# A pair of experts as three tiles of 128 rows in place of four of 96

## The edit

A pair of experts lies as three tiles of 128 partitions: the first 128 slots of each expert, and a third tile with the last 64 slots of the one in partitions 0 to 63 and of the other in 64 to 127. The row load of a pair becomes three transfers of one row per packet. The transposes and the down matmuls of an expert take 128 and 64 rows; the third tile's results go to a PSUM bank of their own (two, in turn) and are copied behind the second expert. There is one scatter for each of the three tiles, and the counts on the semaphores follow. The level rows are worked out from a table of expert numbers that GpSimd writes once, earlier in the kernel.

```diff
+REST = CAP - P          # 64
+XS_LOADS = 16 * 3
+Z_PAIR = 16 * 3
...
-        xs_sb = flat_gu[0:SH, 0:XS].rearrange("p (a n s h) -> p a n s h", a=RING, n=2, s=2)
-        ys_sb = flat_gu[0:SH, XS:XS + 8 * H].rearrange("p (a n s h) -> p a n s h", a=2, n=2, s=2)
+        xs_sb = flat_gu[:, 0:XS].rearrange("p (a s h) -> p a s h", a=RING, s=3)
+        ys_sb = flat_gu[:, XS:XS + 6 * H].rearrange("p (a s h) -> p a s h", a=2, s=3)
...
+        rest_bank = [bank[4], bank[5]]
...
             def load_rows(p, a):
-                dma(xs_sb[:, a, :, :, :].rearrange("p n s h -> p n (s h)"), one(xs_pair, p), ld_xs[a])
+                dma(xs_sb[:, a, 0:2, :], one(xs_pair[:, 0:P, :, :], p), ld_xs[a])
+                for n in range(2):
+                    dma(xs_sb[n * REST:(n + 1) * REST, a, 2:3, :], one(xs_pair[:, P:CAP, n:n + 1, :], p), ld_xs[a])
...
+                    pool.iota(pair_exp[:, :, 0:2], pattern=[[2, PAIRS], [1, 2]], ...)
+                    for n in range(2):
+                        pool.iota(pair_exp[n * REST:(n + 1) * REST, :, 2], pattern=[[2, PAIRS]], base=n, ...)
...
-                for n in range(2):
-                    until(ys_ready, r * E1 + i * UN + 2 * a + n + 1, again)
-                    for h in range(2):
-                        pool.indirect_dma_start(z_dram, ...(ap=z_row[:, a, n, h:h + 1], axis=0),
-                                                ys_sb[:, a % 2, n, h, :], ...).then_inc(st_z[a % 2], 16)
+                for n in range(3):
+                    if n < 2:
+                        until(ys_ready, r * E1 + i * UN + 2 * a + n + 1, again)
+                    else:
+                        until(rest_ready, r * PAIRS + i * RING + a + 1, again)
+                    pool.indirect_dma_start(z_dram, ...(ap=z_row[:, a, n:n + 1], axis=0),
+                                            ys_sb[:, a % 2, n, :], ...).then_inc(st_z[a % 2], 16)
...
                 for k in range(KH):
-                    for h in range(2):
-                        ins = pe.transpose(bank[6 + n][:, k * CAP + h * SH:k * CAP + (h + 1) * SH],
-                                           xs_sb[:, a, n, h, 0:H]...[:, k, :], ident[0:SH, 0:SH])
+                    for h, at in enumerate((slice(0, P), slice(n * REST, (n + 1) * REST))):
+                        ins = pe.transpose(bank[6 + n][:, k * CAP + h * P:(k * CAP + P) if h == 0 else (k + 1) * CAP],
+                                           xs_sb[at, a, 2 if h else n, 0:H]...[:, k, :], ident[at, at])
...
-                for h in range(2):
-                    ins = pe.matmul(bank[2 + n][0:SH, h * H:(h + 1) * H], hid1[:, n, h * SH:(h + 1) * SH],
-                                    wd_sb[:, a, n, :], start=True, stop=True)
-                ins.then_inc(y1_done, 1)
+                pe.matmul(bank[2 + n][:, 0:H], hid1[:, n, 0:P], wd_sb[:, a, n, :], start=True, stop=True)
+                if warm and n == 0:
+                    if not (isinstance(r, int) and isinstance(i, int) and i * RING + u // 2 < 2):
+                        pe.wait_ge(rest_ready, r * PAIRS + i * RING + u // 2 - 1)
+                pe.matmul(rest_bank[u // 2 % 2][n * REST:(n + 1) * REST, 0:H], hid1[:, n, P:CAP], wd_sb[:, a, n, :],
+                          start=True, stop=True).then_inc(y1_done, 1)
...
-                act.copy(ys_sb[:, a, n, :, :].rearrange("p s h -> p (s h)"), bank[2 + n][0:SH, :])\
-                   .then_inc(ys_ready, 1)
+                act.copy(ys_sb[:, a, n, :], bank[2 + n][:, 0:H]).then_inc(ys_ready, 1)
+                if n == 1:
+                    act.copy(ys_sb[:, a, 2, :], rest_bank[a][:, 0:H]).then_inc(rest_ready, 1)
...
-                now = iota64[0:SH, bass.ds(i * UN + 2 * a, 2)]
-                s.link(dve.tensor_tensor(below[:, :, :, :], xs_sb[:, a, :, :, H:H + K1], now..., ALU.is_le))
+                now = pair_exp[:, bass.ds(i * RING + a, 1), :].rearrange("p a s -> p (a s)")
+                s.link(dve.tensor_tensor(below[:, :, :], xs_sb[:, a, :, H:H + K1], now..., ALU.is_le))
```

More of the change, by code:

```diff
@@ L39 @@
 CAP = 192
-SH = CAP // 2
+REST = CAP - P
+XS_LOADS = 16 * 3
+Z_PAIR = 16 * 3
 MORE = -(-(B * N) // CAP)
@@ L185, in build @@
         flat_gu = w_gu[:, :, :, :, :].rearrange("p c k g f -> p (c k g f)")
-        XS = RING * 4 * HX
-        xs_sb = flat_gu[0:SH, 0:XS].rearrange("p (a n s h) -> p a n s h", a=RING, n=2, s=2)
-        ys_sb = flat_gu[0:SH, XS:XS + 8 * H].rearrange("p (a n s h) -> p a n s h", a=2, n=2, s=2)
-        below = sb("below", [SH, 2, 2, K1])
-        level = sb("level", [SH, 2, 2])
-        z_row = sb("z_row", [SH, RING, 2, 2], I32)
+        XS = RING * 3 * HX
+        xs_sb = flat_gu[:, 0:XS].rearrange("p (a s h) -> p a s h", a=RING, s=3)
+        ys_sb = flat_gu[:, XS:XS + 6 * H].rearrange("p (a s h) -> p a s h", a=2, s=3)
+        pair_exp = sb("pair_exp", [P, PAIRS, 3])
+        below = sb("below", [P, 3, K1])
+        level = sb("level", [P, 3])
+        z_row = sb("z_row", [P, RING, 3], I32)
         stage = sb("stage", [P, 1, HX])
@@ L336, in build @@
         ys_ready = sem("ys_ready")
+        rest_ready = sem("rest_ready")
         wexp_in = sem("wexp_in")
@@ L393, in _ @@
                 dma(z_level[a], zeros[:, 0:TILES * H], zero_fill_out)
-            xs_pair = xs_dram.rearrange("(p n q s) h -> p q n (s h)", n=2, q=SH, s=2)
+            xs_pair = xs_dram.rearrange("(p n q) h -> p q n h", n=2, q=CAP)
             out_tile = out.rearrange("b (t p) h -> (b t) p h", p=P)
@@ L433, in load_levels @@
                 for lv in range(K1):
-                    need = [sp.value_load(stores[0:1, n, K1 - 1 - lv:K1 - lv], min_val=64, max_val=64 * (PAIRS // 2))
+                    need = [sp.value_load(stores[0:1, n, K1 - 1 - lv:K1 - lv], min_val=Z_PAIR, max_val=Z_PAIR * (PAIRS // 2))
                             for n in range(2)]
@@ L444, in load_levels_again @@
                 for n in range(2):
-                    sp.wait_ge(st_z[n], (r + 1) * 64 * (PAIRS // 2))
+                    sp.wait_ge(st_z[n], (r + 1) * Z_PAIR * (PAIRS // 2))
                 for lv in range(K1):
@@ L548, in _ @@
                               channel_multiplier=TILES, allow_small_or_imprecise_dtypes=True).then_inc(places_ready, 1)
+                    pool.iota(pair_exp[:, :, 0:2], pattern=[[2, PAIRS], [1, 2]], base=0, channel_multiplier=0,
+                              allow_small_or_imprecise_dtypes=True).then_inc(places_ready, 1)
+                    pool.wait_ge(places_ready, 2)
+                    for n in range(2):
+                        pool.iota(pair_exp[n * REST:(n + 1) * REST, :, 2], pattern=[[2, PAIRS]], base=n,
+                                  channel_multiplier=0, allow_small_or_imprecise_dtypes=True).then_inc(places_ready, 1)
+                    pool.wait_ge(places_ready, 4)
                 for c in range(NCH):
@@ L602, in scatter_pair @@
                 until(z_row_ready, r * PAIRS + i * RING + a + 1, again)
-                for n in range(2):
-                    until(ys_ready, r * E1 + i * UN + 2 * a + n + 1, again)
-                    for h in range(2):
-                        pool.indirect_dma_start(z_dram, bass.IndirectOffsetOnAxis(ap=z_row[:, a, n, h:h + 1], axis=0),
-                                                ys_sb[:, a % 2, n, h, :], None, bounds_check=K1 * B * N - 1,
-                                                oob_is_err=False).then_inc(st_z[a % 2], 16)
+                for n in range(3):
[3 more added lines that the diff above has]
+                        until(rest_ready, r * PAIRS + i * RING + a + 1, again)
+                    pool.indirect_dma_start(z_dram, bass.IndirectOffsetOnAxis(ap=z_row[:, a, n:n + 1], axis=0),
+                                            ys_sb[:, a % 2, n, :], None, bounds_check=K1 * B * N - 1,
+                                            oob_is_err=False).then_inc(st_z[a % 2], 16)
             pool.wait_ge(zero_fill_out, 16 * K1)
@@ L825, in turn_rows @@
                 if n == 0:
-                    pe.wait_ge(ld_xs[a], (r * NI + i + u // UN + 1) * 16)
+                    pe.wait_ge(ld_xs[a], (r * NI + i + u // UN + 1) * XS_LOADS)
                 if not (isinstance(r, int) and isinstance(i, int) and r == 0 and i == 0 and u < 2):
@@ L829, in turn_rows @@
                 for k in range(KH):
-                    for h in range(2):
-                        ins = pe.transpose(bank[6 + n][:, k * CAP + h * SH:k * CAP + (h + 1) * SH],
-                                           xs_sb[:, a, n, h, 0:H].rearrange("p (q k) -> p k q", k=KH)[:, k, :],
-                                           ident[0:SH, 0:SH])
+                    for h, at in enumerate((slice(0, P), slice(n * REST, (n + 1) * REST))):
+                        ins = pe.transpose(bank[6 + n][:, k * CAP + h * P:(k * CAP + P) if h == 0 else (k + 1) * CAP],
+                                           xs_sb[at, a, 2 if h else n, 0:H].rearrange("p (q k) -> p k q", k=KH)[:, k, :],
+                                           ident[at, at])
```

(23 more changed lines are left out.)

## What the kernel has to compute

```python
x = hidden_states.reshape(-1, h)                      # 1024 rows of 256
scores = jax.nn.softmax(x @ gate_weight.T, axis=-1)   # 64 experts
topk_w, topk_idx = jax.lax.top_k(scores, 8)
topk_w = topk_w / jnp.sum(topk_w, axis=-1, keepdims=True)
order = jnp.argsort(topk_idx.reshape(-1))
sorted_tokens = jnp.repeat(x, 8, axis=0)[order]       # the rows, expert by expert
g = jax.lax.ragged_dot(sorted_tokens, w_gate, group_sizes)
u = jax.lax.ragged_dot(sorted_tokens, w_up, group_sizes)
out = jax.lax.ragged_dot(jax.nn.silu(g) * u, w_down, group_sizes)
outs = out[jnp.argsort(order)].reshape(-1, 8, h)
y = jnp.sum(outs * topk_w[:, :, None], axis=1)
```

## Baseline

| what | value |
|---|---|
| median of three runs | 482.84 us |
| the profiled execution: its time, its span | 479.96 us, 478.2 us |
| TensorE matmul busy | 360.9 us (75%) |
| VectorE busy | 296.4 us (62%) |
| GpSimd busy | 254.1 us (53%) |
| ScalarE busy | 172.7 us (36%) |
| from 300 to 350 us: TensorE, VectorE, ScalarE, GpSimd busy | 41.20, 27.16, 23.00, 28.23 us |
| from 300 to 350 us: granted TensorE clock, busy share of the DMA engines | 0.86, 0.63 |

### Its profile

How to read it: one execution, slowest core, us unless ns; L and a number is a source line. 1 busy time by engine, 2 the same in 40 slices (tenths; PEclk the granted TensorE clock), 3 DMA queues, 4 the chain that set the end, 5 groups by cost and what they waited for, 6 DMA issues and landing times.

```text
span 478.2 us, 7411 instructions
## 1 busy us (share of the span) xinstructions
PE 360.9 (75%) x2385; PEld 316.6 (66%) x2385; DVE 296.4 (62%) x1050; ACT 172.7 (36%) x370; POOL 254.1 (53%) x277
## 2 busy tenths in 40 slices
PE   5869999999999993411789778878797988969000
PEld 3556999999899892301679667767696867858000
DVE  2678587987698697232446445554564555555894
ACT  1676552212212210203345444445463554444100
POOL 3527621425874874777257545554575646546400
PEclk9997999999999999555788988988887979797655
DMA  8999996001211110224467656664675746795552
GB/s 302 394 419 418 348 423 273 1 1 52 75 57 47 69 68 35 104 103 141 128 212 217 191 128 202 209 175 149 203 216 184 215 140 203 209 358 164 207 175 89
DMA packets 32587, 87.34 MB, mean 183 GB/s; under 512 B 6757, under 2 KB 8015, under 8 KB 28960
## 3 DMA queue, kind: packets, MB, share of 16 engines
q1 hardware_dynamic: 23104, 69.58, 43.0%
q0 software_dynamic: 9216, 17.10, 10.9%
q10 hardware_dynamic: 224, 0.14, 0.1%
HBM read 47.24 MB, written 43.73 MB: 190 GB/s over the span
## 4 chain that ended last, share of the span: by engine, by line
another core or an unknown queue 39%; PE 33%; SPq 12%; DVE 7%; ACT 4%; issue 3%; DVEq 0%; DMA 0%; ACTq 0%
PE bank L860 12%; SPq L371 11%; PE bank L850 6%; PE bank L831 6%; PE bank L848 5%; DVE x L1534 5%; PE bank L849 4%; ACT w_hi L1073 1%; ACT w_dn L1057 1%; ACT w_gu L1066 1%; DVE w_hi L1434 1%; ACT w_hi L1079 1%; DVE w_dn L1465 1%; SPq L460 1%
## 5 line engine op out<-in xcount | busy, mean ns | idle before, releaser
L606 POOL DMA_INDIRECT levels_out<-w_gu,z_row x128 | 125.0, 976 | 97.1 <-ACT w_gu L1066 58.9
L860 PE MATMUL bank<-ring,w_dn 96*96 96x256 f32 x256 | 78.3, 434 | 20.8 <-DVE w_dn L1465 16.6
L848 PE MATMUL bank<-w_hi 128*96 128x192 f32 x256 | 73.9, 289 | 22.0 <-remote 10.5
L513 POOL DMA_INDIRECT slots_in<-rows,slot x64 | 65.2, 1018 | 19.2 <-issue 15.9
L702 PE MATMUL bank<-gath_r,w_hi 128*128 128x256 f32 (+1 forms) x224 | 72.4, 323 | 0.0
L850 PE MATMUL bank<-w_hi 128*96 128x192 f32 x256 | 70.2, 274 | 0.0
L849 PE MATMUL bank<-w_hi 128*96 128x192 f32 x256 | 70.0, 274 | 0.0
L848 PEld LDWEIGHTS bank<-w_hi 128*96 128x96 f32 x256 | 48.5, 189 | 24.6 <-issue 24.5
L704 PE MATMUL bank<-gath_r,w_gu_r 128*128 128x256 f32 (+1 forms) x224 | 64.4, 287 | 0.0
L860 PEld LDWEIGHTS bank<-ring,w_dn 96*96 96x96 f32 x256 | 42.6, 187 | 32.9 <-DVE w_dn L1465 20.7
L703 PE MATMUL bank<-xn_r,w_hi 128*128 128x256 f32 (+1 forms) x224 | 64.3, 287 | 0.0
(11 more groups left out here) (193 smaller groups left out, 660.3 us busy)
## 6 DMA issues: line engine op xcount, KB each, us to landing
slots_in<-zeros SPq DMA_DIRECT2D x12, 1060.0 KB, 23.3
w_gu<-slots_in SPq DMA_DIRECT2D x32, 397.5 KB
ring<-in_gate_up_dram SPq DMA_DIRECT2D x32, 384.0 KB
levels_out<-zeros SPq DMA_DIRECT2D x8, 1024.0 KB, 20.7
ring<-in_down_dram SPq DMA_DIRECT2D x32, 192.0 KB
levels_out<-w_gu,z_row POOLq DMA_INDIRECT x128
w_dn<-in_down_dram SPq DMA_DIRECT2D x1, 1792.0 KB, 10.0
w_gu<-in_gate_up_dram SPq DMA_DIRECT2D x1, 1792.0 KB, 16.4
```

The costliest lines, as they stand in the source:

```text
L513: pool.indirect_dma_start(xs_dram, bass.IndirectOffsetOnAxis(ap=slot[:, j, k:k + 1], axis=0), rows3[:, j, :], None, bounds_check=E1 * CAP - 1,
L606: pool.indirect_dma_start(z_dram, bass.IndirectOffsetOnAxis(ap=z_row[:, a, n, h:h + 1], axis=0), ys_sb[:, a % 2, n, h, :], None, bounds_ch ...
L848: pe.matmul(o, high, xsT_hi[:, n, k, :], start=(k == 0), stop=False)
L860: ins = pe.matmul(bank[2 + n][0:SH, h * H:(h + 1) * H], hid1[:, n, h * SH:(h + 1) * SH], wd_sb[:, a, n, :], start=True, stop=True)
```

## Timing with the edit

The kernel now needs 1.0% more time.

The changed kernel takes 488.05 us (median of 12 runs) against 483.00 us for the kernel before (12 runs): a ratio of 1.0103, with a 95% interval of 1.0069 to 1.0137. It is slower, by about 5 us, where 475 us was forecast.

What follows compares the result with a forecast made beforehand. The prediction took the expert stage as bound mostly by TensorE's chain, braked at times by GpSimd's scatters. TensorE and ScalarE gain nothing, GpSimd about 8 us, so 483.00 us becomes 475 us, range 462 to 486.

Steps and rivals of the forecast that it cites:

- TensorE gains nothing: as many matmuls, as many moving columns.: In the stage of 64 experts, TensorE's work was taken to stay equal, so this term of the forecast was nothing.
- GpSimd as the brake: In the expert stage, four scatters (5.1 us a pair) outlast TensorE's 4.77; three take 4.0, gaining about 8 us.
- the 21 us of unnamed waits in the chain: Waits in the expert stage for a queue the profile can't name; the gain of about 8 us was taken from them.
- ScalarE gains nothing either.: ScalarE's result copies: two of 583 ns a pair become three of about 0.38 us, 1.15 us against 1.17.
- Smaller packets as the danger: Row loads go from 192 packets of 2,120 bytes a pair to 384 of 1,060; transfers might come later.
- the strongest way to the other side: Rival: the unnamed waits are transfers, not GpSimd; twice the packets lengthen them, giving 488 us; slower was given 0.17.

## Looking back

### Why the prediction was wrong

The main cause of the measured outcome: the transposes of 64 rows and the down matmul of 64 columns make TensorE step six times an expert between shapes, which lengthens its expert from 2.38 us in calm stretches to 3.43 us throughout; this eats the whole gain of the fewer scatters and 5 us more. The changed kernel takes 488.05 us, and the same kernel with no matmul of 64 rows or 64 columns 451.21 us. With nothing but the order of the four transposes changed, so that two of the six steps fall away, it takes 467.61 us.

- **"TensorE gains nothing: as many matmuls, as many moving columns."** This is the step that failed. The counts are right, but that the cost would stay equal was concluded from them, and the diff shows that shapes of 128 and 64 would now alternate. In the trace the four transposes of an expert went from 0.39 to 1.14 us and the down matmuls from 0.86 to 1.13, at the same granted clock; with 128-row shapes throughout and a third more moving columns the transposes took 0.38. The term was put at 0 and measured 37 us. The Trainium skill, TensorEngine Tiling (Array Packing), section Tiling Modes, says: "Changing tiling mode (not just tile) drains the TensorE". If a shape of 64 rows or of 64 columns counts as a mode of its own there, each step adds such a drain; the trace fits that, with 0.17 us a step on average (1.02 us over six), but no run shows what the engine does meanwhile. The 96-row shapes before stand close together, with no such gap.
- **GpSimd as the brake.** Right in kind, and four times too small. Four scatters a pair were put at 5.1 us against 4.77 us of TensorE, and the gain at about 8 us. With three scatters instead of four and nothing else changed (a quarter of the results is not stored), the kernel before took 449.57 us, 33 us less than 483.00; three tiles with no matmul of 64 rows or columns took 451.21 us. The 8 us were taken from the 21 us of unnamed waits in the chain, as if these were waits for the scatters. That reading was wrong: with three scatters the unnamed waits were still 21.3 us (20.7 before). What went were 12.7 us in which TensorE stood still and 19.6 us of its busy time, as its granted clock over the stage rose from 0.87 to 0.99. That the clock would come back with the brake gone was in the argument, but no term of the sum priced it.
- **"ScalarE gains nothing either."** Right: the copies were put at 0.38 us each and took 372 and 378 ns.
- **Smaller packets as the danger.** The row loads' packets became half as large and twice as many, and the strongest way to the other side, longer transfers, was given as 488 us; 488.05 was measured, but for another reason, so the agreement is chance. The loads' queue was busy 51.9% of 223 us over 21,147 packets, that is 88 ns a packet instead of 127; over the whole span it took 43.0% both before and after, and the DMA share from 300 to 350 us went from 0.63 to 0.62. With the same small packets and no matmul of 64 rows or columns the kernel took 451.21 us.
- **What is not settled.** Why an expert still takes 2.8 us on average without the steps, where TensorE's own work is 2.4; some 20 us of unnamed waits are part of it, but what they wait for is not shown. By which of the waits the scatters held TensorE in the kernel before: the prediction named VectorE's working out of the rows' places and the result buffers, which both wait for earlier scatters, and no run took these apart, nor GpSimd's own time from that of its DMA queue. For the transposes the order alone shows that the steps cost the time; at the down matmul the shape of 64 columns and the two steps around it went together, so their prices are not told apart. Of the 7 us by which the profiled span grew, 3.8 lie between the first and the last down matmul (210.0 before, 213.8 after); the rest lies ahead of them, and there single profiles differ by as much (the first down matmul begins at 234.5 us before, at 237.7 us after, and at 238.7 us in the kernel before with three scatters, which has the old loads).

### What to carry to other kernels

Count TensorE's shapes, not only its matmuls and columns: where a tile of 64 rows or 64 columns is put between full ones, ask how often the engine goes back and forth, group equal shapes, or run the small one as a full shape and throw half away (the same transposes with a third more columns took a third of the time here). An engine that is just slower per unit of work than the one on the chain (5.1 against 4.77 us) can cost far more than the chain shows of it: with a quarter of its scatters gone the kernel was 33 us faster, and more of that came from TensorE's higher granted clock (19.6 us less busy) than from the time it stood still (12.7 us less).

### What the runs showed of the hardware

- A step between a shape of 128 and one of 64 cost 0.17 us on average here (1.02 us over six; 0.33 us over the two that another order of the transposes took away), in fp32, at a granted clock of 1.00; shapes of 96 rows or 96 columns beside those of 128 cost none that the timeline shows.
- A scatter of 128 rows cost GpSimd 978 ns on average; one of 96 rows cost 976 ns in the kernel before and 922 ns with three a pair (88.5 us over 96). So a third more rows cost at most some 6% more, and the number of scatters counts far more than their rows.
- TensorE can be busy all the time and stay at a granted clock of 0.50: with 8 of the 12 gate and up matmuls of an expert cut from 192 to 96 columns it worked 50.00 of 50 us at 0.50 and the kernel took 534.6 us, where the kernel with all columns had 0.86. Less work made the kernel 51 us slower. No run here tells why.
- In the kernel before, TensorE's signal sometimes reached ScalarE well beyond the end that the profile models. At 379 to 387 us of that kernel (ScalarE, then GpSimd, then TensorE; the idle time before and what ended it stand in brackets):

```profile
379.76 0.48 ACT L1073 CAST w_hi<-bank 128x384 fp32r<-128x384 f32 x1 [0.92 <-PE bank L831]
384.09 0.33 ACT L1057 ACTIVATE w_dn<-bank 96x192 f32<-96x192 f32 x1 [3.85 <-remote]
```

```profile
380.31 0.92 POOL L606 DMA_INDIRECT levels_out<-w_gu,z_row  x1 [0.30 <-issue]
381.54 0.92 POOL L606 DMA_INDIRECT levels_out<-w_gu,z_row  x1 [0.30 <-issue]
385.74 0.92 POOL L606 DMA_INDIRECT levels_out<-w_gu,z_row  x1 [3.28 <-ACT w_gu L1066]
```

```profile
382.01 0.25 PE L850 MATMUL bank<-w_hi 128*96 128x192 f32 x1
384.93 2.02 PE L860 MATMUL bank<-ring,w_dn 96*96 96x256 f32 x4 [2.66 <-DVE w_dn L1465]
```

The last gate and up matmul ends at 382.26 us by the profile, and ScalarE's gate (L1057), which by the kernel waits for its signal alone, starts at 384.09, 1.83 us later. TensorE stands still for 2.66 us, and its next down matmuls take 2.02 us instead of 1.03: the granted clock is 1.00 up to 384 us and 0.50 (1.2 GHz) from there to 390. GpSimd issued its scatters without a pause up to 382.46 us, but waits like this one are not what fewer scatters took away: ScalarE's gate waited 14.7 us for signals that the profile can't place in the kernel before, in six waits, and 16.2 us, in eight, with three scatters a pair. What holds the signal back is not shown.
